# Spreading the expert weights over 128 rows: a matmul on split rows, or a DMA from one row

## The diff under test

The weights are no longer split into high and low parts and no longer multiplied by a matrix of ones. PE turns the eight float32 columns to eight rows, ACT copies them to `cw_rows` as float32, and the sync engine's queue issues eight DMAs a turn, each of which reads one row of 2 KB 128 times and writes `cw_spread[:, e]`, 128 rows of 2 KB. DVE's `scale` reads that tile in SBUF in place of a PSUM bank. The load and copy of the matrix of ones go, and the loop of the output stores is written out together with the new DMAs.

```diff
@@ sync engine
-            sp.wait_ge(s["res_ok"], setup_level("res_ok", 3, 0))
-            sp.dma_start(expert_rows[:], a["expert_rows"]).then_inc(rows_in, 16)
-
-            with sp.Fori(0, B) as b:
-                sp.wait_ge(s["res_ok"], level("res_ok", 3, b, 1))
-                sp.dma_start(out_dram[bass.ds(b, 1)].rearrange("o p t d -> p (o t) d"),
-                             x[:, bass.ds(b, 1)].rearrange("p o t d -> p (o t) d")).then_inc(out_done, 16)
+
+            for b in range(B + 1):
+                if b < B:
+                    sp.wait_ge(s["cw_rows_ok"], level("cw_rows_ok", 3, b, 1))
+                    for e in range(E):
+                        if b > 0:
+                            sp.wait_ge(s["scaled"], level("scaled", 3, b - 1, IC * (e + 1)))
+                        sp.dma_start(cw_spread[:, e], cw_rows[e:e + 1, :].unsqueeze(1).broadcast_to([1, P, T])).then_inc(cw_in[e], 16)
+                if b > 0:
+                    sp.wait_ge(s["res_ok"], level("res_ok", 3, b - 1, 1))
+                    sp.dma_start(out_dram[b - 1], x[:, b - 1]).then_inc(out_done, 16)
@@ scalar engine
-            act.wait_ge(rows_in, 16)
-            copy(expert_rows_r[:], expert_rows[:]).then_inc(s["w_hi"], 1)
...
-                                act.wait_ge(s["cw_spread"], level("cw_spread", 3, b, 0))
-                            copy(cw_rows[:], y_ps[0:2 * E].rearrange("p t d -> p (t d)")).then_inc(s["cw_rows_ok"], 1)
+                                for e in range(E):
+                                    act.wait_ge(cw_in[e], b * 16)
+                            copy(cw_rows[:], y_ps[0:E].rearrange("p t d -> p (t d)")).then_inc(s["cw_rows_ok"], 1)
@@ vector engine, rank_experts and scale
-                v.tensor_copy(cw_parts[:, :, 0:E].bitcast(F32R), cw[:]).then_inc(s["rank_step"], 1)
-                dve.wait_ge(s["rank_step"], level("rank_step", 3, b, 7))
-                v.tensor_tensor(cw_parts[:, :, E:2 * E].bitcast(F32R), cw[:], cw_parts[:, :, 0:E],
-                                ALU.subtract).then_inc(s["rank_step"], 1)
...
-                dve.wait_ge(s["cw_spread"], level("cw_spread", 3, b, u // IC))
+                dve.wait_ge(cw_in[u // IC - 1], b * 16 + 16)
...
-                v.tensor_tensor(act_s[:, u % 2], act_f[:, u % (2 * IC)], weight_bank(u // IC), ALU.mult).then_inc(s["scaled"], 1)
+                v.tensor_tensor(act_s[:, u % 2], act_f[:, u % (2 * IC)], cw_spread[:, u // IC - 1], ALU.mult).then_inc(s["scaled"], 1)
@@ tensor engine
-                    ins = nc.tensor.transpose(y_ps[0:2 * E, t], cw_parts[:, t], ident[:])
+                    ins = nc.tensor.transpose(y_ps[0:E, t], cw[:, t], ident[:])
...
-            def spread_weights(b, n):
-
-                pe.wait_ge(s["cw_rows_ok"], level("cw_rows_ok", 3, b, 1))
-                if n >= 3 or has_last(b):
-                    pe.wait_ge(s["scaled"], level("scaled", 3, b, IC * (n - 2)))
-                mm(weight_bank(n), expert_rows_r[:, n - 1], cw_rows[:], start=True, stop=True).then_inc(s["cw_spread"], 1)
```

More of the change, by code:

```diff
@@ L203, in build @@
             yt_sum = sb("yt_sum", [P, T])
[L204 to L207, removed]
+            cw_rows = sb("cw_rows", [E, T])
+            cw_spread = sb("cw_spread", [P, E, T])
             above = sb("above", [P, NT, E * E])
@@ L223, in build @@
             "w_turned": [(3, 0), (0, 0), (0, 0), (2 * NE + 1, 0)],
-            "w_hi": [(7, 0), (0, 0), (4, 0), (2 * NE + 2, 0)],
+            "w_hi": [(7, 0), (0, 0), (4, 0), (2 * NE + 1, 0)],
             "w_lo": [(3, 0), (0, 0), (6, 0), (2 * NE + 1, 0)],
@@ L272, in build @@
             "score_ok": [(0, 0), (0, 0), (0, 0), (0, 1)],
-            "rank_step": [(0, 0), (0, 0), (0, 0), (0, 8)],
+            "rank_step": [(0, 0), (0, 0), (0, 0), (0, 6)],
             "act_ok": [(0, 0), (0, 0), (0, 0), (0, NE * IC)],
@@ L279, in build @@
             "cw_rows_ok": [(0, 0), (0, 0), (0, 0), (0, 1)],
-            "cw_spread": [(0, 0), (0, 0), (0, 0), (0, E)],
             "scaled": [(0, 0), (0, 0), (0, 0), (0, E * IC)],
@@ L283, in build @@
         s = {name: ctx.enter_context(nc.semaphore(name)) for name in RISES}
-        first_in, x_in, w0_in, turn_in, qk_in, rest_in, bias_in, rows_in, out_done = (
+        first_in, x_in, w0_in, turn_in, qk_in, rest_in, bias_in, out_done = (
             ctx.enter_context(nc.semaphore(n)) for n in ("first_in", "x_in", "w0_in", "turn_in", "qk_in", "rest_in",
-                                                         "bias_in", "rows_in", "out_done"))
+                                                         "bias_in", "out_done"))
         e_in = [ctx.enter_context(nc.semaphore(f"e_in{i}")) for i in range(RAW_SLOTS)]
+        cw_in = [ctx.enter_context(nc.semaphore(f"cw_in{i}")) for i in range(E)]
         def level(name, stage, b, k):
@@ L487, in rounds_after @@
             return {IC: [1], IC + 1: [], 2 * IC: [], 2 * IC + 1: [IC, IC + 1]}.get(u, [u - 2])
-        def weight_bank(n):
-            return proj_ps[1][:] if n % 2 else y_ps[:].rearrange("p t d -> p (t d)")
         def started(b):
@@ L1221, in rank_experts @@
                 dve.wait_ge(s["rank_step"], level("rank_step", 3, b, 5))
-                v.scalar_tensor_tensor(cw[:], rank[:], 1.5, score[:], ALU.is_lt, ALU.mult).then_inc(s["rank_step"], 1)
-                dve.wait_ge(s["rank_step"], level("rank_step", 3, b, 6))
                 if has_last(b):
                     dve.wait_ge(s["cw_turned"], level("cw_turned", 3, b, 0))
-                v.tensor_copy(cw_parts[:, :, 0:E].bitcast(F32R), cw[:]).then_inc(s["rank_step"], 1)
-                dve.wait_ge(s["rank_step"], level("rank_step", 3, b, 7))
-                v.tensor_tensor(cw_parts[:, :, E:2 * E].bitcast(F32R), cw[:], cw_parts[:, :, 0:E],
-                                ALU.subtract).then_inc(s["rank_step"], 1)
+                v.scalar_tensor_tensor(cw[:], rank[:], 1.5, score[:], ALU.is_lt, ALU.mult).then_inc(s["rank_step"], 1)
             def product(b, u):
@@ L1617, in router @@
                 if has_last(b):
-                    pe.wait_ge(s["scaled"], level("scaled", 3, b, 0))
+                    pe.wait_ge(s["cw_rows_ok"], level("cw_rows_ok", 3, b, 0))
                 mm(y_ps[:, :, 0:E], ones_dist_r[:, 0:P], rb_parts[:], start=True, stop=False, skip_group_check=True)
@@ L1625, in turn_weights @@
             def turn_weights(b):
-                pe.wait_ge(s["rank_step"], level("rank_step", 3, b, 8))
+                pe.wait_ge(s["rank_step"], level("rank_step", 3, b, 6))
                 for t in range(NT):
-                    ins = nc.tensor.transpose(y_ps[0:2 * E, t], cw_parts[:, t], ident[:])
+                    ins = nc.tensor.transpose(y_ps[0:E, t], cw[:, t], ident[:])
                 ins.then_inc(s["cw_turned"], 1)
-            def spread_weights(b, n):
-                pe.wait_ge(s["cw_rows_ok"], level("cw_rows_ok", 3, b, 1))
-                if n >= 3 or has_last(b):
-                    pe.wait_ge(s["scaled"], level("scaled", 3, b, IC * (n - 2)))
-                mm(weight_bank(n), expert_rows_r[:, n - 1], cw_rows[:], start=True, stop=True).then_inc(s["cw_spread"], 1)
             def inner(b, n):
@@ L1674, in expert_turn @@
                         ins.then_inc(s["y_ok"], 1)
-                    if started(b) and n >= 3:
-                        spread_weights(b, n)
                     if finished(b, n):
@@ L1680, in expert_turn @@
                         turn_weights(b)
[L1681 to L1685, removed]
             turns2(pe, expert_turn)
```

## The program it belongs to

```python
shared = _expert(x, Wg_s, Wu_s, Wd_s)
logits = jnp.einsum('bsh,eh->bse', x, Wr) + rb
probs = jax.nn.sigmoid(logits)
scores, idx = jax.lax.top_k(probs, TOP_K)                      # TOP_K = 2
cw = (jax.nn.one_hot(idx, 8) * scores[..., None]).sum(-2)      # [8, 512, 8]
out = shared
for e in range(8):
    out = out + cw[..., e:e + 1] * _expert(x, Wg[e], Wu[e], Wd[e])
# _expert: silu(x @ Wg.T) * (x @ Wu.T) @ Wd.T
x = x + _layernorm(out)
```

## Baseline

| | before |
|---|---|
| time, median of 3 | 1650.6 us (1648.81 to 1656.08) |
| profiled execution, its own time | 1643.52 us |
| its span | 1641.7 us |
| PE busy over the span | 1459.5 us (89%) |
| DVE busy | 1038.8 us (63%) |
| ACT busy | 856.7 us (52%) |
| POOL busy | 562.6 us (34%) |
| PE busy in the stretch 1366 to 1408 us, within the expert stage | 41.53 of 42.00 us |
| DVE, ACT, POOL busy in that stretch | 30.91, 23.33, 25.01 us |
| granted clock, DMA share in that stretch | 1.00, 0.02 |

### Its profile

How to read it: one execution, slowest core, us unless ns; L and a number is a source line. 1 busy time by engine, 2 the same in 40 slices (tenths; PEclk the granted TensorE clock), 3 DMA queues, 4 the chain that set the end, 5 groups by cost and what they waited for, 6 DMA issues and landing times.

```text
span 1641.7 us, 32507 instructions
## 1 busy us (share of the span) xinstructions
PE 1459.5 (89%) x11178; PEld 871.2 (53%) x11178; DVE 1038.8 (63%) x2269; ACT 856.7 (52%) x1995; POOL 562.6 (34%) x737
## 2 busy tenths in 40 slices
PE   5889999999999868688999999998986999999997
PEld 3444444444444336355555555555545777777775
DVE  4766867668676649646556565565525677667665
ACT  4666666566666522145445454444544545555553
POOL 2655656556565514000000000000001555555555
PEclk9999999999999969559768787787877999999999
DMA  7100000000000000000000000000001000000000
GB/s 143 25 1 1 1 0 0 0 0 0 0 0 1 1 20 1 1 2 4 2 3 3 3 3 3 3 3 3 3 2 50 1 8 6 2 5 6 6 7 13
DMA packets 40258, 13.77 MB, mean 8 GB/s; under 512 B 23440, under 2 KB 39836, under 8 KB 40148
## 3 DMA queue, kind: packets, MB, share of 16 engines
q1 hardware_dynamic: 40148, 12.27, 3.3%
HBM read 9.64 MB, written 2.10 MB: 7 GB/s over the span
## 4 chain that ended last, share of the span: by engine, by line
PE 50%; issue 17%; DVE 16%; POOL 9%; ACT 4%; SPq 1%; DMA 1%; POOLq 0%; ACTq 0%; DVEq 0%
POOL act_lo L687 7%; PE proj_ps L1482 6%; PE proj_ps L1285 6%; PE unit_ps L1379 5%; PE unit_ps L1525 4%; PE proj_ps L1327 4%; PE proj_ps L1287 3%; PE proj_ps L1286 3%; PE unit_ps L1521 3%; DVE negmax L1051 2%; ACT probs L749 2%; DVE negmax L1166 2%; DVE delta L966 2%; PE score_ps L1525 2%; DVE qa L1130 1%
## 5 line engine op out<-in xcount | busy, mean ns | idle before, releaser
L629 POOL TENSOR_TENSOR on_diag<-probs,ident 128x256 f32<-128x256 f32 x256 | 186.7, 729 | 208.0 <-ACT probs L749 205.7
L749 ACT ACTIVATE probs<-unit_ps,negmax 128x128 f32<-128x128 f32 (+3 forms) x352 | 183.7, 533 | 77.0 <-DVE negmax L1051 75.9
L1166 DVE TENSOR_REDUCE negmax<-unit_ps 128x2 f32<-128x768 f32 (+3 forms) x160 | 132.3, 847 | 135.2 <-PE unit_ps L1525 135.2
L687 POOL TENSOR_TENSOR act_lo<-act_s,act_hi 128x512 fp32r<-128x512 f32 x128 | 164.1, 1289 | 144.7 <-ACT act_hi L884 144.5
L851 ACT ACTIVATE pt<-unit_ps 128x256 f32<-128x256 f32 (+1 forms) x192 | 114.4, 632 | 132.4 <-PE unit_ps L1525 129.9
L1051 DVE TENSOR_REDUCE negmax<-unit_ps 128x2 f32<-128x256 f32 (+3 forms) x176 | 141.8, 818 | 55.7 <-PE unit_ps L1379 50.5
L1379 PE MATMUL unit_ps<-k_all,q_all 64*128 64x128 f32 (+3 forms) x704 | 147.5, 497 | 0.0
L1238 DVE TENSOR_TENSOR act_f<-silu,unit_ps 128x512 f32<-128x512 f32 x144 | 97.5, 685 | 76.3 <-ACT silu L900 72.1
L1521 PE MATMUL unit_ps<-sub_bf 32*128 32x96 bf16 (+3 forms) x2816 | 114.7, 218 | 34.7 <-DVE qa L1130 26.3
L612 POOL TENSOR_TENSOR prstd<-pvar,power 128x4 f32<-128x4 f32 x32 | 32.3, 1009 | 329.3 <-DVE pvar L934 328.6
L900 ACT ACTIVATE silu<-unit_ps 128x512 f32<-128x512 f32 x144 | 85.2, 597 | 110.9 <-PE unit_ps L1287 104.4
(11 more groups left out here) (231 smaller groups left out, 3325.1 us busy)
## 6 DMA issues: line engine op xcount, KB each, us to landing
x<-in_L_attn_x SPq DMA_DIRECT2D x8, 256.0 KB, 4.6
out<-x SPq DMA_DIRECT2D x8, 256.0 KB, 2.3
qa<-negmax_rows SPq DMA_DIRECT2D x64, 8.0 KB
w_raw<-in_L_attn_P_q SPq DMA_DIRECT2D x1, 512.0 KB, 5.4
w_raw<-in_L_attn_P_k SPq DMA_DIRECT2D x1, 512.0 KB, 7.3
w_raw<-in_L_attn_P_v SPq DMA_DIRECT2D x1, 512.0 KB, 7.6
po_raw<-in_L_attn_P_o SPq DMA_DIRECT2D x1, 512.0 KB, 4.4
e_raw<-in_L_ffn_Wg SPq DMA_DIRECT2D x4, 128.0 KB, 2.3
```

The source lines that it names most:

```text
L629: nc.gpsimd.tensor_tensor(on_diag[:, u % 2], probs[:, u % NU, :, P * t:P * (t + 1)], ident[:].unsqueeze(1).broadcast_to([P, 2, P]), ALU.mu ...
L687: nc.gpsimd.tensor_tensor(act_lo[:, n % NA, i], (act_s if n else act_f)[:, i], act_hi[:, n % NA, i].bitcast(F32), ALU.subtract).then_inc(s ...
L749: nc.scalar.activation(probs[:, u % NU, i, 0:w], score_units[u % NU][:, i, 0:w], ACT.Exp, bias=negmax[:, t, 2 * c + i:2 * c + i + 1], accu ...
L1166: v.tensor_reduce(negmax[:, t, GH * g + 2 * pair:GH * g + 2 * pair + 2], fill_ps(2 * (SLOTS * g + u))[:, :, at:at + P * (t + 1)], AX_X, AL ...
```

## Measured

Slower: a run takes 19.9% more time than it did.

The changed kernel takes 1977.2 us (median of 4, 1972.5 to 1985.6) against 1652.9 us before: a ratio of 1.199, 95% interval 1.193 to 1.204. It is slower by 324 us.

The account below looks back on a forecast made before the run. PE bounds the expert stage before; after, DMA sets the turn: 9.4 us to the rows, 80 of DMA and 1.4 of scaling, 91 us for 46.4, eight times 44 more, about 2000 us, range 1800 to 2130.

Parts of the forecast that it names:

- That PE bounds the expert stage before: Expert stage before the change: PE busy 41.53 of 42 us at the full granted clock, a turn taking 46.4 us.
- That reads of one row go one after the other, at the pace of one to two DMA engines: Weight DMAs, eight a turn: 128 reads of one SBUF row queue up, 14 to 7 us for 256 KB, say 10.
- That DMA then sets the turn, in series with the way to the next weight rows: Expert stage, changed kernel: 9.4 us to the rows, 80 of DMA, 1.4 of scaling, 91 us a turn against 46.4.
- the way to the next weight rows: Expert stage, from a turn's last scaling to the next turn's weight rows: 9.4 us, passing before the DMAs.
- The way to the other side, 1627 us: Weight DMAs: one row read as fast as 128, first weights at about 1410.3 us, PE's whole gain kept; faster 0.17.
- the gain on PE: Expert stage: 64 spreading matmuls taken off PE, worth about 21 us over eight turns.
- the chance of 0.17 for a faster kernel: Whole kernel: chance given to a faster outcome, beside same 0.04 and slower 0.79.

## Afterwards

### Why the prediction was right, and where a step of it was wrong

The main cause of the measured outcome: each of the eight transfers of a turn reads one row of SBUF 128 times, and one row gives its bytes at about 28 GB/s, so 256 KB take 9.3 us, eight of them one after the other set the turn, and the turn grows from 46.4 to 87.3 us. With 128 different rows as the source, on the same queue and behind the same waits, transfers of the same size landed in 2.6 us and the kernel took 1674 us instead of 1977; with half of each row, at the same number of packets, the landings came 4.8 us apart.

- **That PE bounds the expert stage before.** It held: with the spreading matmuls gone, transfers of 128 rows in their place and the multiplier left in PSUM, the turn fell from 46.4 to 43.6 us.
- **That reads of one row go one after the other, at the pace of one to two DMA engines: 7 to 14 us for 256 KB, say 10.** That many reads of one row share one low rate held, and the size was a little high: 9.3 us between landings, and 77.0 us for all eight, not 80. The reason given for the pace did not hold. It was taken from what one engine moved, 18 GB/s, but at least 15 of the 16 engines work at once, each at about 1.03 us for a packet of 2 KB, where a packet from 128 rows takes 0.09. That 28 GB/s lies between the pace of one engine and of two was luck. The Trainium skill, "SBUF — State Buffer", section "Door 1: The DMA port swizzle", gives 27.6 GB/s for transfers on partitions 0 to 3; the 28 GB/s of this trace agree. The trace of the changed kernel speaks for a limit that the first four rows share: only where the queue passes from the fourth row to the fifth do about twenty packets a turn take 0.08 us, and at no other change of row. This was not tested by moving the rows.
- **That DMA then sets the turn, in series with the way to the next weight rows.** It held: 9.0 + 77.0 + 1.3 us, against 9.4 + 80 + 1.4 in the prediction, a turn of 87.3 us against 91, and 1977 us against 2000.
- **The way to the other side, 1627 us, if one row were read as fast as 128.** This step failed. Its condition was made true by reading 128 rows, and the kernel took 1674 us, still 1.4% slower than before. Left out was that the weight's move from PSUM to SBUF gives DVE's scaling two inputs in SBUF. A piece that began during POOL's subtraction, which reads SBUF, took 1.65 us on average and ended 0.55 us after it (43 of 128); the others took 0.68, which makes 1.00 on average. The turn was 50.5 us, although PE had less to do, since PE now waited for DVE. Reading the multiplier from PSUM again, with the same transfers, gave 1620 us and a turn of 43.6, so that the gain on PE was rightly seen; giving the kernel before a multiplier in SBUF, with its matmuls and no transfers, took it from 1656 to 1691 us. The Trainium skill, "SBUF — State Buffer", section "Who interferes with whom", says that a DVE instruction with two SBUF inputs contends with a GpSimd instruction that reads SBUF; a piece that took 1.66 us and ended 0.54 us after POOL's subtraction agrees.
- **So the chance of 0.17 for a faster kernel was too high for the reason given.** The reads of one row and the move of the multiplier to SBUF both had to be harmless, and neither was. In the changed kernel the second hardly shows (0.72 us a scaling): DVE and POOL mostly wait for DMA, and only 8 of the 128 scalings began during a subtraction.

### What to carry to other kernels

Before spreading one row of SBUF over the partitions by DMA, divide the bytes written (not those of the row) by the 28 GB/s seen here, and compare with how often a transfer is needed: 9.3 us against one expert in some 5 us here. The same row, stored to DRAM first and read from there, landed in 4.9 us with up to eight transfers in flight, and the kernel took 1682 us instead of 1977. Rows placed further apart than the eight neighbours here were not tried.

When an operand moves from PSUM to SBUF, look at what POOL does at that time: here the operation's mean duration rose by half, from 0.68 to 1.00 us, although its work was the same. A PSUM bank filled by a matmul of 0.33 us was the cheaper place for this weight (1653 us against 1682 with the rows read from DRAM).

### What the runs showed of the hardware that had not been expected

- The operations beside the scaling suffered too: normalizing (`xn`, SBUF to SBUF) took 0.83 us a piece with the multiplier in SBUF and 0.45 before, and the addition of the residual (`x` and `delta`, both in SBUF) 1.20 against 0.69 when 128 rows were read. Seven of the eight additions then began during POOL's subtraction, before none did; why the normalizing grew was not isolated.
- POOL lost less than DVE: its subtraction took 1.39 us on average with the multiplier in SBUF against 1.29 before. With 128 rows read, the 39 that began during a scaling took 1.62 us, the others 1.29.
- A queue that is filled with slow transfers delays what stands behind it: the output store of 256 KB landed after 15.1 us instead of 2.3. Here nothing waited for it: the last store, with no transfer ahead of it, landed after 2.3 us.
